# Reordering VectorE's work between the blocks of attention and between the chunks of a quantized FFN

### Which function is being tuned?

```python
def attn(x, proj_weight, attn_weight, value_weight, out_w, out_b):
    h = einsum('bse,end->bsnd', x, proj_weight)
    q = einsum('bsnd,ndh->bsnh', h, attn_weight)
    w = softmax(einsum('bsnh,brnh->bsnr', q, h) / 64)
    v = einsum('brnd,ndh->brnh', h, value_weight)
    return einsum('bsnr,brnh->bsnh', w, v).reshape(b, s, -1) @ out_w.T + out_b

def act_quant(x):
    scale = 127.0 / clip(max(abs(x), axis=-1, keepdims=True), 1e-05)
    return clip(round(x * scale), -128.0, 127.0) / scale

def ffn(x, w_gate, w_up, w_down):          # bitlinear: act_quant(x) @ weight_quant(w).T
    gate = silu(bitlinear(x, w_gate))
    return bitlinear(gate * bitlinear(x, w_up), w_down)

x = x + attn(layernorm(x), ...)
x = x + ffn(layernorm(x), ...)
```

### What does the change do?

In attention `emit_qhead` is split. Its TensorE part is emitted where it was; its part on VectorE and GpSimd (q copies, maximum, DMA, bias row) now comes behind the scaling of the block's output, ahead of the `attn_tm` DMA.

In the FFN the work of chunk fc+1 is emitted inside chunk fc: the squares on ScalarE ahead of the gate/up loop, the statistics on VectorE between its iterations 16 and 17, the square roots behind the 24th SiLU, the quantization behind the loop and ahead of the row maximum, the transposes and the row of scales behind chunk fc's residual. `f_xqf` and `f_m2r` are doubled, there is a second pair `f_rhi2`, `f_rlo2`, and the transposes of the scales write `pf_t0` and `pf_t1` instead of `pf_r`.

```diff
-            def emit_qhead(scof_n, bts_gate, gcb_mark):
+            def emit_qhead_te(scof_n, gcb_mark):
                 @blk.tensor            # q = h x aw, six matmuls
                 ...
+                return hm
+
+            def emit_qhead_dve(hm, bts_gate):
                 @blk.vector            # q_hi, q_lo, mq_t
                 ...
                 @blk.gpsimd            # DMA mq_row<-mq_t
                 ...
                 @blk.vector            # csc, crow
                 ...
@@ for sc_i in range(4) @@
+                if sc_i < 3:
+                    nexthead = emit_qhead_te(scof + 512, g_cb.n)
+
                 if pend is not None:
                     @blk.vector
                     def _(v, P=pend):
                         emit_resid(v, P)
-
-                if sc_i < 3:
-                    curhead = emit_qhead(scof + 512, bts, g_cb.n)
                 ...
                     v.tensor_tensor(attnB_s[0:64, 0:512], pb_av[3][0:64, 0:512],
                                     fbB_t[0:64, 0:512], ALU.mult)
                     v_af.inc(v.drain())
+
+                if sc_i < 3:
+                    emit_qhead_dve(nexthead, bts)
+                    curhead = nexthead
 
                 @blk.gpsimd
                 def _(gp):
                     v_af.w(gp, bvaf + 4)
                     d_pk.inc(gp.dma_start(out=attn_tm[64:128, 0:512],
                                           in_=attnB_s[0:64, 0:512]), 16)
```

The FFN, cut to the order in which the blocks are emitted (the bodies of the `A_` functions are those of the blocks before, but for the double buffers and the waits):

```diff
+        A_stats_dve(0, fC, None)
+        ...
+        A_quant_dve(0, fC, None)
+        A_xqT_te(0, fC)
+        A_xqT_dve(0, fC)
+        A_frT_te(0, fC)
+        A_fr_dve(0, fC, None)
+
         for fc in range(NFC if stage != 'ffndbg' else 1):
-            ...
-            @blk.vector
-            def _(v):
-                ...
-                    v.scalar_tensor_tensor(f_xq[:, st2 * E:(st2 + 1) * E],
-                    ...
+            @blk.scalar
+            def _(sc):
+                if fN is not None:
+                    v_res.w(sc, all_res)
+                    v_f1.w(sc, fC['bvst'] + 2)
+                    v_fq.w(sc, fC['bvfq'] + 2)
+                    for st2 in range(2):
+                        gst = (fc + 1) * 2 + st2
+                        a_f1.inc(sc.activation(
+                            f_ln[:, st2 * E:(st2 + 1) * E],
+                            x_tm[:, gst * E:(gst + 1) * E], AFT.Square,
+                            accum_out=f_st[:, st2 * 8:st2 * 8 + 1]))
+                        sc.drain()
+                for oc in range(NOC):
+                    v_gr.w(sc, bvgr + oc + 1)
+                    if oc >= 1:
+                        v_gu.w(sc, bvgu + oc)
+                    a_si.inc(sc.activation(f_si[:], f_gr[:], AFT.Silu))
+                    if oc == 24 and fN is not None:
+                        for st2 in range(2):
+                            cs = st2 * 8
+                            v_f1.w(sc, fN['bvst'] + st2 + 1)
+                            a_f2.inc(sc.activation(
+                                f_st[:, cs + 5:cs + 6], f_st[:, cs + 4:cs + 5],
+                                AFT.Sqrt, bias=eps_t[:, 0:1], scale=1.0))
+                            sc.drain()
             ...
+            @blk.vector
+            def _(v):
+                for oc in range(0, 17):
+                    fold_iter(v, oc)
+
+            if fN is not None:
+                A_stats_dve(fc + 1, fN, fC)
+
+            @blk.vector
+            def _(v):
+                for oc in range(17, NOC + 1):
+                    fold_iter(v, oc)
                 v.tensor_tensor(f_mx[:], f_mx[:], f_mx2[:], ALU.max)
                 v_gu.inc(v.drain())
 
+            if fN is not None:
+                A_quant_dve(fc + 1, fN, fC)
             ...
+            if fN is not None:
+                A_xqT_te(fc + 1, fN)
+                A_xqT_dve(fc + 1, fN)
+                A_frT_te(fc + 1, fN)
+                A_fr_dve(fc + 1, fN, btbc)
+                fC = fN
```

More of the change, by code:

```diff
@@ L674, in emit_outproj @@
                         t_op.inc(last)
-            def emit_qhead(scof_n, bts_gate, gcb_mark):
-                qo = ((scof_n // 512) % 2) * 512
+            def emit_qhead_te(scof_n, gcb_mark):
                 hm = dict(btq=t_q.n, bvqe=v_qe.n, btct=t_ct.n, bvcd=v_cd.n,
@@ L697, in _ @@
                     t_q.inc(last)
+                return hm
+            def emit_qhead_dve(hm, bts_gate):
+                qo = ((hm['scof'] // 512) % 2) * 512
                 @blk.vector
@@ L739, in _ @@
                     v_cd.inc(v.drain())
-                return hm
             pend = None
-            curhead = emit_qhead(0, t_s.n, g_cb.n)
+            curhead = emit_qhead_te(0, g_cb.n)
+            emit_qhead_dve(curhead, t_s.n)
             for sc_i in range(4):
@@ L977, in build_program @@
         f_v = fsb("f_v", [128, E], F32)
-        f_xqf = fsb("f_xqf", [128, 8 * FSC], BF16)
+        f_xqf = fsb("f_xqf", [128, 2 * 8 * FSC], BF16)
         f_gu = fsb("f_gu", [128, NOC * FSC], F32)
@@ L995, in build_program @@
         f_rlo = fsb("f_rlo", [1, FSC], BF16)
-        f_m2r = fsb("f_m2r", [1, 256], F32)
+        f_m2r = fsb("f_m2r", [1, 512], F32)
+        f_rhi2 = fsb("f_rhi2", [1, FSC], BF16)
+        f_rlo2 = fsb("f_rlo2", [1, FSC], BF16)
         f_mgr = fsb("f_mgr", [1, 256], F32)
@@ L1024, in build_program, with snapA, A_stats_dve @@
                 dbg_aps[nm] = nc.dram_tensor(nm, sh, dt, kind="ExternalOutput").ap()
[L1026 to L1050, removed]
+        def snapA():
+            return dict(basq=a_f1.n, bvst=v_f1.n, bars=a_f2.n, bvfq=v_fq.n,
+                        btxt=t_xt.n, bvxe=v_xe.n, btfr=t_fr.n, bvfr=v_fr.n)
+        def A_stats_dve(fcn, fan, fac):
             @blk.vector
@@ L1054, in _ @@
                 for st2 in range(2):
-                    gst = fc * 2 + st2
+                    gst = fcn * 2 + st2
                     cs = st2 * 8
[L1057 to L1060, removed]
+                    a_f1.w(v, fan['basq'] + st2 + 1)
+                    if fac is not None:
+                        a_f2.w(v, fac['bars'] + 2)
                     v.reduce_sum(f_st[:, cs + 1:cs + 2],
@@ L1063, in _ @@
                     v.drain()
-                    v.tensor_single_scalar(f_st[:, cs + 2:cs + 3], f_st[:, cs + 1:cs + 2],
-                                           1.0 / E, ALU.mult)
+                    v.tensor_single_scalar(f_st[:, cs + 2:cs + 3],
+                                           f_st[:, cs + 1:cs + 2], 1.0 / E, ALU.mult)
                     v.drain()
@@ L1072, in _, with A_quant_dve @@
                         f_st[:, cs + 3:cs + 4], ALU.mult, ALU.subtract))
[L1074 to L1083, removed]
+                    v.drain()
+        def A_quant_dve(fcn, fan, fac):
             @blk.vector
@@ L1087, in _ @@
                 s_g.w(v, 1)
-                t_fr.w(v, btfr)
-                v_mx.w(v, bvmx)
+                a_f2.w(v, fan['bars'] + 2)
+                a_f1.w(v, fan['basq'] + 2)
+                if fac is not None:
+                    t_fr.w(v, fac['btfr'] + 2)
+                    t_xt.w(v, fac['btxt'] + 16)
                 for st2 in range(2):
-                    gst = fc * 2 + st2
+                    gst = fcn * 2 + st2
                     cs = st2 * 8
-                    a_f2.w(v, bars + st2 + 1)
-                    if fc >= 1 and st2 == 0:
-                        v_xe.w(v, bvxe)
+                    c0 = st2 * 8
                     v.reciprocal(f_st[:, cs + 6:cs + 7], f_st[:, cs + 5:cs + 6])
@@ L1102, in _ @@
                     v_f2.inc(v.drain())
-                    c0 = st2 * 8
                     v.reduce_max(f_sc[:, c0:c0 + 1], f_ln[:, st2 * E:(st2 + 1) * E],
@@ L1111, in _ @@
                     v.drain()
-                    v.tensor_single_scalar(f_sc[:, c0 + 3:c0 + 4], f_sc[:, c0 + 2:c0 + 3],
-                                           127.0, ALU.mult)
+                    v.tensor_single_scalar(f_sc[:, c0 + 3:c0 + 4],
+                                           f_sc[:, c0 + 2:c0 + 3], 127.0, ALU.mult)
                     v.drain()
@@ L1124, in _, with A_xqT_te @@
                     v_fq.inc(v.drain())
+        def A_xqT_te(fcn, fan):
             @blk.tensor
             def _(te):
[L1128 to L1131, removed]
+                v_fq.w(te, fan['bvfq'] + 2)
+                t_fg.w(te)
+                v_dt.w(te)
                 for st2 in range(2):
@@ L1135, in _ @@
                         if tid >= 2:
-                            v_xe.w(te, bvxe + tid - 1)
+                            v_xe.w(te, fan['bvxe'] + tid - 1)
                         t_xt.inc(te.transpose(
@@ L1140, in _, with A_xqT_dve @@
                             id32[:]))
+        def A_xqT_dve(fcn, fan):
+            xp = (fcn % 2) * 8 * FSC
             @blk.vector
@@ L1146, in _, with A_frT_te @@
                         tid = st2 * 8 + ib
-                        t_xt.w(v, btxt + tid + 1)
+                        t_xt.w(v, fan['btxt'] + tid + 1)
```

(144 more changed lines are left out.)

### What did one profiled run look like?

One profiled execution on the slowest core, in us unless ns is written; L12 is line 12 of the kernel. 1 busy time (PEld: TensorE's weight loads), 2 busy tenths in 40 slices (PEclk: granted clock), 3 DMA queues, 4 the chain that ended last, 5 costly groups with the idle time before them and its releaser, 6 DMA issues.

```text
span 8582.5 us, 74809 instructions; the slowest of 8 cores (8544.1 to 8582.5 us)
## 1 busy us (share of the span) xinstructions
PE 4967.9 (58%) x21542; PEld 1947.6 (23%) x21542; DVE 2920.8 (34%) x6992; ACT 1592.8 (19%) x2602; POOL 82.2 (1%) x134
## 2 busy tenths in 40 slices
PE   0004467788778774457877787885345453353453
PEld 0002222222222212222222222222223232232232
DVE  5664431211211125541121112113543434435434
ACT  0000023233233330013333332331000000000000
POOL 0000000000000000000000000000000000000000
PEclk9996678889888886668888888996566666566566
DMA  7640000000000001000000000003333343343343
GB/s 266 238 147 32 30 9 2 5 1 2 5 2 1 2 16 32 32 16 2 2 4 2 4 2 2 1 2 65 64 83 81 76 89 65 68 95 67 74 89 69
DMA packets 837224, 395.55 MB, mean 46 GB/s; under 512 B 803939, under 2 KB 804067, under 8 KB 830692
## 3 DMA queue, kind: packets, MB, share of 16 engines
q1 hardware_dynamic: 827044, 353.00, 17.0%
q0 software_dynamic: 9792, 37.78, 1.2%
HBM read 352.95 MB, written 33.55 MB: 45 GB/s over the span
## 4 chain that ended last, share of the span: by engine, by line
PE 53%; DVE 24%; DMA 8%; issue 7%; DVEq 6%; ACT 0%; SPq 0%; ACTq 0%; POOLq 0%; POOL 0%
PE pb_av L763 23%; PE pb_s L782 9%; PE pb_av L466 4%; PE pf_d L1407 2%; PE pf_u L1234 2%; PE pf_g L1229 2%; PE pf_d L1234 2%; PE pb_av L662 2%; PE pf_d L1229 2%; DMA f_wd<-wdq 2%; DVE ln_lo L484 2%; DVE ln_hi L482 2%; DVE f_guq L1380 1%; DVE f_gr L1371 1%; DVE f_mx L1257 1%
## 5 line engine op out<-in xcount | busy, mean ns | idle before, releaser
L823 ACT ACTIVATE w<-pb_s,cbias 128x512 f32<-128x512 f32 x2048 | 1296.9, 685 | 1578.7 <-PE pb_s L782 1578.2
L763 PE MATMUL pb_av<-w,vA 128*65 128x512 f32 x2048 | 1124.2, 631 | 0.0
L763 PE MATMUL pb_av<-w,vB 128*65 128x512 f32 x2048 | 1063.0, 601 | 0.0
L1407 PE MATMUL pf_d<-f_guq,f_wd 128*128 128x256 bf16 x2048 | 297.7, 320 | 643.8 <-DVE f_guq L1380 543.0
L704 DVE CAST q_hi<-pb_q 128x512 bf16<-128x512 f32 x32 | 22.1, 691 | 1749.1 <-PE pb_q L691 1749.1
L782 PE MATMUL pb_s<-q_hi,h_hi 64*128 64x512 bf16 x2048 | 440.4, 402 | 230.1 <-ACT w L823 207.6
L782 PE MATMUL pb_s<-q_lo,h_hi 64*128 64x512 bf16 x2048 | 432.7, 394 | 0.0
L782 PE MATMUL pb_s<-q_hi,h_lo 64*128 64x512 bf16 x2048 | 431.1, 393 | 0.0
L763 PEld LDWEIGHTS pb_av<-w,vB 128*65 128x65 f32 x2048 | 287.7, 140 | 617.5 <-issue 617.5
L451 PE MATMUL pb_q<-id32s,lnt 128*128 128x128 f32 x128 | 52.7, 412 | 616.6 <-DVE lnt L435 590.5
L644 DVE TENSOR_TENSOR x_tm<-x_tm,pb_av 128x512 f32<-128x512 f32 x256 | 176.1, 688 | 684.0 <-PE pb_av L662 575.8
(11 more groups left out here) (211 smaller groups left out, 5840.5 us busy)
## 6 DMA issues: line engine op xcount, KB each, us to landing
f_wg<-wgq SPq DMA_DIRECT2D x256, 256.0 KB, 3.3
f_wu<-wuq SPq DMA_DIRECT2D x256, 256.0 KB, 4.0
f_wd<-wdq SPq DMA_DIRECT2D x64, 1024.0 KB, 8.2
wraw<-wgT SPq DMA_DIRECT2D x16, 2048.0 KB, 10.7
wraw<-wuT SPq DMA_DIRECT2D x16, 2048.0 KB, 10.4
wraw<-wdT SPq DMA_DIRECT2D x64, 512.0 KB, 4.4
xa<-x_full SPq DMA_DIRECT2D x64, 512.0 KB, 3.3
x_tm<-x_full SPq DMA_DIRECT2D x16, 512.0 KB, 13.8
```

Of the source, the lines that this page charges most:

```text
L763: last = te.matmul(pb_av[2 + hidx][0:65, 0:512], vb[:, o:o + 65], w32[:, wofs:wofs + 512], start=(rc == 0), stop=(rc == NRC - 1))
L823: a_e.inc(sc.activation(w32[:, slot:slot + 512], pb_s[hidx][:, 0:512], AFT.Exp, bias=cbias[:, 2 * scpar + hidx:2 * scpar + hidx + 1], scal ...
L1407: last = te.matmul(pd[:, 0:FSC], f_wd[:, (ec % 2) * 4096 + ic * 128:(ec % 2) * 4096 + (ic + 1) * 128], f_guq[:, ic * FSC:(ic + 1) * FSC], ...
```

### How fast was the old version?

| | |
|---|---|
| time, median of 2 runs | 8693.09 us (8682.83 to 8703.34) |
| profiled execution, its own time | 8584.04 us |
| its span, slowest core (all cores) | 8582.5 us (8544.1 to 8582.5) |
| mean granted TensorE clock by core | 0.767 to 0.771 |
| TensorE busy | 4967.9 us, 58% |
| VectorE busy | 2920.8 us, 34% |
| ScalarE busy | 1592.8 us, 19% |
| chain that ended last | PE 53%, DVE 24%, DMA 8%, issue 7%, DVEq 6% |

### What did the forecast say?

The prediction saw ScalarE waiting for `cbias` behind VectorE's serial chain between query blocks, and serial statistics between FFN chunks. 8693 less 82 (attention) less 36 (FFN) gave 8575 us, range 8520 to 8650.

### What happened to the run time?

Change in run time: -1.3%.

| | before | after |
|---|---|---|
| time, all executions | 8720.73 us median of 25 | 8694.2 us median of 28 |
| ratio | 1 | 0.9872 (95% interval 0.9828 to 0.9915) |
| fastest execution | 8581.2 us | 8459.94 us |
| span and granted clock of core 7 of the profile | 8566.9 us, 0.768 | 8463.6 us, 0.771 |
| TensorE, VectorE, ScalarE busy on core 7 | 4961.5, 2922.2, 1590.3 us | 4957.9, 2925.1, 1591.2 us |

The kernel became 1.28% faster, some 110 us of the 8583 us of before's profiled span. No engine has less to do: only waits went.

The account below looks back on a forecast made before the run.

Parts of the forecast that it names:

- The attention term: Between query blocks: reciprocals start 7.4 us earlier, 4.0 go back for q work; net 3.4 at 24 boundaries, 82 us.
- The statistics left the serial path: Between FFN chunks: 4.2 us of statistics leave the serial path; with the other terms net 5 us at 7 boundaries, 36 us.
- a TensorE round trip: Between FFN chunks: the quantization, moved behind the gate/up loop ahead of the maximum, hides about 0.7 us of it.
- row transposes: Between FFN chunks: they no longer share one buffer, which saves 0.5 us.
- The statistics inside the gate/up loop: FFN loop: they run where VectorE idles 3.85 us per iteration, so cost perhaps 0.3 us.
- The square roots and their table loads: FFN gate/up loop: they fit into ScalarE's slack.
- The way to slower: Q copies delay scores, DMAs queue, attention gains nothing; statistics (4 us), table loads (2.6) exposed against 5 saved: 8705 us.

### Why was the prediction right, and which terms were off?

**The main cause.** The kernel became 1.28% faster, some 110 of 8583 us. The gain comes from attention. Each query block ends in a chain on VectorE with two small DMAs that had to be waited for: one brings the maximum of |q| of the next block to one partition (`mq_row`), one brings the second head's output beside the first (`attn_tm`). Before, VectorE waited for the first ahead of the reciprocals and for the second behind them. After, both are issued 0.56 us apart and the waits overlap. VectorE's wait for `attn_tm` fell from 95.9 to 23.8 us and ScalarE's for the exp bias from 1230.2 to 1145.7 us. With the attention part alone, attention took 4519.7 us where it had taken 4609.3. With the q work moved behind both copies, so that the waits followed one another again while the reciprocals still came first, the stretch between two blocks went from 26.6 back to 29.9 us (30.1 before the change), and the wait for `attn_tm` to 96.0. So of the 3.5 us at each boundary 3.3 are the overlap, and the early start of the reciprocals by itself gives 0.2.

**The attention term was right.** The prediction let the reciprocals start when the last attention-value matmul ends, which saves 7.4 us up to the issue of the `attn_tm` DMA, and gave 4.0 back behind it for the q work: 3.4 net, at 24 boundaries 82 us. Measured on the mean of the boundaries: the reciprocals start 7.5 us earlier (3.04 us behind the start of the last exp, 10.56 before); from the end of the product of the output with its scale to `cbias` it takes 8.6 us (8.4 forecast, 4.6 before), so 4.0 go back; the stretch is 3.5 us shorter, 83 us in all, and ScalarE's wait 84.5 us shorter. The mechanism was as forecast and so were its two terms, not only their difference. Of the 8.4 us the prediction spelled out only 6.6 (2.2 of q instructions, 2.87 of waiting, 1.5 of small operations); the greater part of the rest are `attn_hi` and `attn_lo`, which take 1.45 us up to `cbias` on core 7 (2910.14 to 2911.59).

Attention as a whole became 90 us shorter, and the forecast had nothing for the rest. Some 5 us of it lie inside the blocks, whose 32 stretches of exps sum to 2847.6 us with the attention part alone and 2852.5 before. They lie in the first 8 exps of a block (12.28 us before, 12.12 with the attention part alone, 11.95 with the q work behind both copies, means). TensorE's granted clock there is 0.770, 0.781 and 0.791 on the mean, and 1.00 (2.4 GHz) in the rest of the block; between the block's first scores and its first exp TensorE has nothing but two one-column matmuls to run, for 7.2, 5.9 and 4.9 us. The clock is up again a little sooner where that pause is shorter; that the pause is the reason wasn't tested.

**The statistics left the serial path, but the net was over-sized.** The forecast was 5 us a chunk and 36 in all. Four terms made it up:

- Between the chunks 18.0 us went at each of 7 boundaries (206.5 to 80.3 us), statistics and quantization together. Behind the loop 13.5 came back at each (96.2 to 190.9 us). That is the quantization, which the prediction had said would only change its serial place. The balance is 4.5 us, where the terms forecast 5.4 (statistics 4.2, which the rows that it names put at 4.14 without the reciprocal that stays with the quantization, a TensorE round trip that the quantization hides 0.7, row transposes 0.5).
- The missing 0.9 is first the row transposes. The forecast gave them 0.5 us because they no longer share one buffer. From the start of the last two copies of `f_xqf` to `f_fb` it took 3.82 us before (7575.27 to 7579.09) and 3.82 after (7793.39 to 7797.21): they now wait for that copy, in whose buffers they write, where before the first ran beside it. The other 0.4 was not taken apart; it lies at the edges of the quantization, which for one begins in its new place with an issue gap of 0.46 us behind the loop.
- The statistics inside the gate/up loop were put at 0.3 us a chunk and cost 1.4. This is the term that was mis-sized most. The prediction set some 4.2 us of statistics against an idle time of VectorE of 3.85 us per iteration, which is near what the loops before the change show (3.6 us on the mean, 3.0 to 4.0 in nine iterations of ten). But the insert takes longer than its own instructions. From the last operation of the loop ahead of it to the next `f_gr` pass 4.6 us (7551.88 to 7556.50), with issue gaps of 0.25, 0.23 and 0.30 us ahead of, between and behind its halves, 1.0 more than the idle time. Iteration 16 took 6.55 us instead of 5.46. Iteration 17 took 5.77 instead of 5.43, although nothing was added to it: TensorE had stood 3.3 us instead of 2.3, and over its next 16 matmuls the granted clock was 0.52, against 0.59 in the loop's other iterations (means with the FFN part alone, 8 cores and 7 chunks), so that they took 3.46 us instead of 3.17. With the statistics in two halves behind iterations 16 and 20, all four iterations took 5.5 us.
- The square roots and their table loads behind the 24th SiLU cost nothing, as forecast: iterations 24 and 25 took 5.54 and 5.42 us with them (the FFN part alone) and 5.39 and 5.54 before (means of 8 cores). ScalarE's timeline of the changed kernel shows the room, 3.29 us of idle time behind them. The load for the next SiLU comes only when that SiLU may start and makes it 1.28 us later, but VectorE reads its result only behind the next `f_gr`, which waits for TensorE:

```profile
7597.44 0.42 ACT L1263 ACTIVATE f_si<-f_gr 128x256 f32<-128x256 f32 x1 [5.42 <-DVEq L1319]
7597.87 1.28 ACT L1268 ACT_TABLE_LOAD   x1
7599.17 0.72 ACT L1268 ACTIVATE f_st<-f_st,eps_t 128x1 f32<-128x1 f32 x2
7603.18 1.28 ACT L1263 ACT_TABLE_LOAD   x1 [3.29 <-DVEq L1319]
7604.48 0.42 ACT L1263 ACTIVATE f_si<-f_gr 128x256 f32<-128x256 f32 x1
```

The Trainium skill ("ScalarE: Activation LUTs", What ACT_TABLE_LOAD costs) gives about 1283 ns for a table load and some 1380 ns more for a drain, about 2.66 us for each switch to another set. The 1.28 us agree. The drain does not show here: the first load starts 0.01 us behind the SiLU ahead of it, and the operations behind the two loads start 0.02 us behind them; by this trace a switch takes 1.28 us.

So the FFN saves 4.5 less 1.4, 3.1 us a chunk and 22 us in all by these terms. The FFN part alone made the FFN 26 us shorter on the mean of 8 cores (2682.4 to 2656.1), and on cores 6 and 7 of the changed kernel it was 16 to 19 us shorter; what lies between is loops and down projections that vary by 10 to 20 us from core to core. Against the 36 us of the forecast that is 14 us too many by the terms, 8 of them for the insert, 6 for the balance between the two serial places.

**The sum.** 83 and 22 are 105 us, with the 5 inside the blocks 110. The ratio 0.9872 on 8583 us is 110, but its interval spans 73 to 148 us, so that the terms meet it so closely is in part chance; the spans of cores 6 and 7 became 100 and 103 us shorter. The forecast was 118 us of 8693, a ratio of 0.9864: an over-estimate of 14 us in the FFN, an under-estimate of some 6 in attention, which offset one another in part. What can be compared is the saving, not the absolute 8575 us, which stood on the median of two executions.

**The way to slower did not come.** It had the two DMAs queue behind one another. The wait for `attn_tm` would then have stayed near 96 us; it was 23.8. It had the q copies delay the next scores: TensorE did wait for them, in one stretch 5.30 us until 2906.01, but the block's first scores were done at 2907.49 and the exps wait for `cbias` at 2911.59, so the scores had 4 us to spare. It had 4 us of statistics and 2.6 us of table loads exposed in the loop: 1.4 us of the first were, and none of the second.

### What carries over to other kernels?

Where an in-order engine waits twice in a serial chain for small DMAs that don't depend on each other, bring the two issues together and put the work for one under the wait for the other; count what comes back behind the wait as well as what goes ahead of it, and don't credit work that merely starts earlier: here that alone gave 0.2 us of 3.5. Moving work is worth only what its new place hides: here 18.0 us went and 13.5 came back, because the quantization moved from one serial stretch to another. An insert into a loop has to fit into the idle time of an iteration together with the issue gaps at its edges: 4.6 us in one piece against 3.6 us of idle time cost 1.4 us, in two halves it was free.

### What did the hardware show that was not expected?

- The cost of the insert had a second part. With the FFN part alone TensorE's pause behind the insert is 3.3 us on the mean, where it is 2.3 in the loop's other iterations. Behind it the 16 matmuls of 256 columns ran at a granted clock of 0.52 and took 3.46 us; in the other iterations they ran at 0.59 and took 3.17 us. That is nearly all of the 0.34 us by which this iteration was longer. With the insert in two halves the pause was 2.3 us, the clock 0.58 and the matmuls 3.22 us. A single pair of iterations shows nothing of this: the clock moves in the loop without any insert too, and four in ten of the other iterations run at 0.50 to 0.55, close to the lower level of 1.2 GHz, where behind the insert it is nearly eight in ten.

The windows of core 7 over the 16 matmuls of four iterations in a row, the third behind the insert, the others behind the usual pause of 2.26 us (length, then busy us of PE, PEld, DVE, ACT, POOL, the granted clock, DMA share, GB/s):

```profile
7546.29:7549.79 3.50, 3.50 (x16) 2.16 (x16) 0.00 (x0) 0.36 (x1) 0.00 (x0) 0.53 0.46 93
7552.05:7554.75 2.70, 2.70 (x16) 1.78 (x16) 2.17 (x5) 0.36 (x1) 0.00 (x0) 0.67 0.55 111
7558.51:7562.08 3.57, 3.57 (x16) 2.17 (x16) 0.00 (x0) 0.37 (x1) 0.00 (x0) 0.50 0.00 0
7564.35:7567.90 3.55, 3.55 (x16) 2.16 (x16) 0.00 (x0) 0.36 (x1) 0.00 (x0) 0.50 0.51 113
```

- Two DMAs issued by GpSimd 0.56 us apart landed so that the first was waited for 2.91 us (2.90 alone) and the second not at all: the second did not lengthen the first. The second's own time from issue to landing stayed at 2.2 us in the median.
